# Half-size attention state and tile pairs added before the layernorm sums, in an FFN-attention-FFN kernel

## The edit

1. Paired sums. For 42 blocks of x and 14 of y, VectorE adds tiles 0 to 3 to tiles 4 to 7, once for the squares and once for the values, and the sums' matmuls take 4 tiles instead of 8. In FFN steps the sums stand behind the third K tile instead of the first; in attention behind the K projection instead of ahead of Q, x's at the fourth head pair instead of the fifth.
2. Compact state. State and scaled state keep only the diagonal blocks (64 columns per sequence, not 128). The output from the state comes first and the one from scores last; both output products and the update are done by 64x64 or 128x64 tiles.
3. First step. The second x is loaded after half of the receptance weights, and its sums stand between the receptance matmuls.
4. With these, the order of ScalarE's and VectorE's work around the layernorms.

```diff
+def paired(L):
+    return lx(4) <= L <= lx(F2 - 1) or L >= lx(F2 + 2)
...
-    hst = at("hst", NJ * TW, BF16, FW + 8 * KB)
+    hst = at("hst", NJ * HW, BF16, FW + 12 * KB)
...
             wload_rows("wkf", W[0]["wkf"], s_wk0)
+            wload_rows("wr", W[0]["wr"], s_wr0, (0, 1))
             xbload(1)
-            wload_rows("wr", W[0]["wr"], s_wr0)
+            wload_rows("wr", W[0]["wr"], s_wr0, (2, 3))
...
+            def pair_stats(L, sums):
+                if row_ops(L - 1) == 0:
+                    e.wait_ge(v_var, L)
+                else:
+                    e.wait_ge(a_rs, rows_done(L - 1))
+                e.wait_ge(v_pair, pairs_done(L))
+                for j in range(4):
+                    for g, ones in enumerate([onesneg, onesneg, onespos, onespos]):
+                        t = TW * (j + (4 if g < 2 else 0)) + HW * (g % 2)
+                        n = mm(PL[32 * g:32 * g + 32, 0:HW], ones[:], sums[:, t:t + HW],
+                               start=(j == 0), stop=(j == 3), tile_position=(0, 32 * g))
+                n.then_inc(t_stat, 1)
...
             def ffn(i):                                  # TensorE
                 for m in range(NJ):
                     ffn_k(i, m)
-                    if nxt and i != 1 and m == 0:
-                        xstats(i + 1)
+                    if nxt and i != 1 and m == 2:
+                        if paired(lx(i + 1)):
+                            pair_stats(lx(i + 1), xsq)
+                        else:
+                            xstats(i + 1)
...
             def outputs(N):
+                e.wait_ge(v_hp, N + 1)
+                for b in range(4):
+                    for hh in range(2):
+                        r = slice(64 * hh, 64 * hh + 64)
+                        i = mm(PY[r, 128 * b:128 * b + 128], hp[N % 3][r, 64 * b:64 * b + 64],
+                               q[N % 3][r, 128 * b:128 * b + 128], start=(b == 0), stop=False,
+                               tile_position=(64 * hh, 64 * hh))
+                i.then_inc(t_yo, 1)
...
                     for b in range(4):
-                        i = mm(PH[:, 128 * b:128 * b + 128], kT[N % 3][:, 128 * b:128 * b + 128],
-                               V[:, D * b + 128 * j:D * b + 128 * j + 128], start=(b == 0), stop=(b == 3))
+                        for hh in range(2):
+                            v0 = D * b + 128 * j + 64 * hh
+                            i = mm(PH[64 * hh:64 * hh + 64, 64 * b:64 * b + 64],
+                                   kT[N % 3][:, 128 * b + 64 * hh:128 * b + 64 * hh + 64], V[:, v0:v0 + 64],
+                                   start=(b == 0), stop=(b == 3), tile_position=(0, 64 * hh))
                     i.then_inc(t_h, 1)
-                e.wait_ge(v_hp, N + 1)
-                e.wait_ge(t_yi, N + 1)
+                e.wait_ge(v_st, 2 * N + 2)
+                e.wait_ge(t_yo, N + 1)
                 for b in range(4):
-                    i = mm(PY[:, 128 * b:128 * b + 128], hp[N % 3][:, 128 * b:128 * b + 128],
-                           q[N % 3][:, 128 * b:128 * b + 128], start=False, stop=(b == 3))
+                    for hh in range(2):
+                        v0 = D * b + 128 * j + 64 * hh
+                        i = mm(PY[64 * hh:64 * hh + 64, 128 * b:128 * b + 128], V[:, v0:v0 + 64],
+                               st[N % 2][hh][:, 128 * b:128 * b + 128], start=False, stop=(b == 3),
+                               tile_position=(0, 64 * hh))
...
+            def pair_squares(L, sums):                   # VectorE
+                e.tensor_tensor(sums[:, 0:2048], sums[:, 0:2048], sums[:, 2048:4096], ALU.add).then_inc(v_pair, 1)
+            def pair_sums(L, sums, src):
+                e.wait_ge(v_pair, pairs_done(L) - 1)
+                e.tensor_tensor(sums[:, 2048:4096], src[:, 0:2048], src[:, 2048:4096], ALU.add).then_inc(v_pair, 1)
...
             def ffn(i):                                  # VectorE
-                for j in range(3):
-                    mix_r(i, j)
+                if pairs:
+                    pair_x_squares(i + 1)
+                mix_r(i, 0)
+                if pairs:
+                    pair_x(i + 1)
+                mix_r(i, 1)
                 square_k(i, 0)
...
             def scale_h(N):
                 for b in range(4):
                     i = e.scalar_tensor_tensor(
-                        hp[N % 3][:, 128 * b:128 * b + 128].rearrange("p (h c) -> p h c", h=2),
-                        hst[:, TW * j + 128 * b:TW * j + 128 * b + 128].rearrange("p (h c) -> p h c", h=2),
-                        A2[:, s2_ + b:s2_ + b + 1],
-                        A1[:, s1_ + 2 * b:s1_ + 2 * b + 2].unsqueeze(2).to_broadcast([128, 2, 64]),
+                        hp[N % 3][:, 64 * b:64 * b + 64], hst[:, HW * j + 64 * b:HW * j + 64 * b + 64],
+                        A2[:, s2_ + b:s2_ + b + 1], A1[:, s1_ + b:s1_ + b + 1].to_broadcast([128, 64]),
                         ALU.mult, ALU.mult)
...
             def update_h(N):
-                    e.tensor_tensor(hst[:, tile(j)], PH[:, :], hp[N % 3][:], ALU.add).then_inc(v_h, 1)
+                    e.tensor_tensor(hst[:, HW * j:HW * j + HW], PH[:, 0:HW], hp[N % 3][:], ALU.add).then_inc(v_h, 1)
...
+                if j == 1 and 1 <= a < NG - 1:           # VectorE in attention, at the end of a head pair
+                    pair_y(a - 1)
+                elif j == 2 and not last:
+                    pair_x_squares(A0 + a + 1)
+                    pair_x(A0 + a + 1)
```

More of the change, by code:

```diff
@@ L53, in norm_at @@
         return ("y", a - 1)
-    return ("x", A0 + a + 1) if j == 4 else None
+    return ("x", A0 + a + 1) if j == 3 else None
 def xa_slot(z):
@@ L106, in row_ops, with pairs_done @@
     return 8 if lx(2) <= L <= lx(A0) or L >= lx(F2 + 2) else 1
+def paired(L):
+    return lx(4) <= L <= lx(F2 - 1) or L >= lx(F2 + 2)
+def pairs_done(L):
+    return 2 * sum(paired(n) for n in range(L + 1))
 def rows_done(L):
@@ L169, in build_program @@
     V = at("V", 4 * D, BF16, FW)
-    hst = at("hst", NJ * TW, BF16, FW + 8 * KB)
+    hst = at("hst", NJ * HW, BF16, FW + 12 * KB)
     o = FW + 16 * KB
-    hp = [at(f"hp{s}", TW, BF16, o + KB * s) for s in range(3)]
+    hp = [at(f"hp{s}", HW, BF16, o + KB * s) for s in range(3)]
     q = [at(f"q{s}", TW, BF16, o + KB * (3 + s)) for s in range(3)]
@@ L216, in build_program @@
     vecs = at("vecs", 64, F32, o + 512)
-    A1 = at("A1", 3 * 8, F32, o + 1056)
+    A1 = at("A1", 3 * 4, F32, o + 1056)
     wob = at("wob", 8, F32, o + 1152)
@@ L265, in build_program @@
     a_xsq = sem("x_squares")
+    v_pair = sem("tile_pairs_added")
     v_var = sem("var_row")
@@ L274, in build_program @@
     t_q, t_kk, t_g, t_vt, t_o = sem("mm_q"), sem("mm_k"), sem("mm_g"), sem("mm_vt"), sem("mm_o")
-    t_s, t_yi, t_h, t_y = sem("mm_S"), sem("mm_Y_intra"), sem("mm_H"), sem("mm_Y")
+    t_s, t_yo, t_h, t_y = sem("mm_S"), sem("mm_Y_state"), sem("mm_H"), sem("mm_Y")
     a_la, a_epos, a_eneg, a_A = sem("loga"), sem("exp_pos"), sem("exp_neg"), sem("chunk_decay")
@@ L319, in spread_rows @@
                     e.wait_ge(v_app, 4 * (F2 if kind == "x" else min(A0 + idx + 2, F2) + (idx == NG - 2)))
-                elif idx > A0 + 1:
-                    e.wait_ge(v_yn, 4 * (idx - A0 - 1))
                 for r, (row, a_row, out, s_out) in enumerate([(ems, a_ems, nm, s_nm), (eps_, a_ep_row, rs, s_rs)]):
+                    if c > 1:
+                        e.wait_ge(s_out, 16 * (c - 1))
                     e.wait_ge(a_row, by_rows(L))
@@ L325, in spread_rows @@
                     e.wait_ge(s_row[r], 16 * c)
+                    if kind == "x" and A0 + 1 < idx < F2:
+                        e.wait_ge((v_yc, v_yn)[r], 4 * (idx - A0 - 1))
                     e.dma_start(out=out[:], in_=d_rows[r].rearrange("h t -> (h t)").partition_broadcast(128)
@@ L358, in sync @@
             for N in range(NN):
-                ln = norm_at(N)
-                if ln:
+                ln, last = norm_at(N), N // NJ == NG - 1
+                if ln and last:
                     spread_rows(*ln)
@@ L366, in sync @@
                 e.dma_start(out=bt(kT[N % 3][:]), in_=k_[N % 3][:], transpose=True).then_inc(s_kt[N % 3], 16)
+                if ln and not last:
+                    spread_rows(*ln)
                 if N == NN - 4:
@@ L395, in wload, with wload_rows @@
                             in_=d_w[name].rearrange("(i p) e -> p i e", p=128)).then_inc(s, 16)
-            def wload_rows(name, dst, sems):
-                for c in range(4):
+            def wload_rows(name, dst, sems, parts=range(4)):
+                for c in parts:
                     e.dma_start(out=dst[:, 2 * D * c:2 * D * c + 2 * D].rearrange("p (i e) -> p i e", i=2),
@@ L583, in ffn_first @@
                             n.then_inc(t_k, 1)
-                xstats(1)
                 ffn_k(0, 6)
-                bcast_mean(lx(1))
                 ffn_k(0, 7)
-                bcast_rstd(lx(1))
                 for k in range(NJ):
```

(106 more changed lines are left out.)

## What the kernel has to compute

```python
# x: (32, 2048, 1024) f32; layernorm without gain; weights 1024 x 1024
def ffn(x):
    x_prev = shift_by_one_token(x)                 # zeros first
    xr = mu_r * x + (1 - mu_r) * x_prev
    xk = mu_k * x + (1 - mu_k) * x_prev
    return sigmoid(xr @ W_r.T) * (square(relu(xk @ W_k.T)) @ W_v.T)

def attn(x):                                       # 16 heads of 64
    q, k, v = x @ Wq.T, x @ Wk.T, x @ Wv.T
    a = sigmoid(x @ Wg.T)
    # per head: h = a_t[:, None] * h + k_t[:, None] * v_t[None, :];  y_t = q_t @ h
    return (layernorm(y) * gamma + beta) @ Wo.T

x = x + 0.5 * ffn(layernorm(x))
x = x + attn(layernorm(x))
x = x + 0.5 * ffn(layernorm(x))
```

## Baseline

| | |
|---|---|
| median of 3 runs | 2742.12 us (2741.18 to 2742.15) |
| profiled execution | 2741.43 us |
| its span, slowest core | 2739.9 us (cores 2733.4 to 2739.9) |
| granted TensorE clock of the cores | 0.996 to 0.998 |
| TensorE busy | 2669.9 us, 97% |
| VectorE busy | 2089.7 us, 76% |
| ScalarE busy | 1355.1 us, 49% |
| GpSimd busy | 222.9 us, 8% |

### Profiler output for the unedited kernel

The page is one execution under the profiler, slowest core; times in us unless marked ns, Lnnn a source line. Parts: engine busy times, 40 slices in busy tenths (PEclk is TensorE's granted clock), DMA queues, the critical chain, the costliest instruction groups (busy, mean ns, idle before and its releaser), DMA issues.

```text
span 2739.9 us, 53695 instructions; the slowest of 8 cores (2733.4 to 2739.9 us)
## 1 busy us (share of the span) xinstructions
PE 2669.9 (97%) x17164; PEld 1261.6 (46%) x17456; DVE 2089.7 (76%) x3574; ACT 1355.1 (49%) x2782; POOL 222.9 (8%) x372
## 2 busy tenths in 40 slices
PE   6999999999989999999999999999999999999998
PEld 2444444444444444444444444444444444444444
DVE  5777777777578877878887878887787777777775
ACT  3555455554544455444455444455444555455551
POOL 1000000000001101111101111101111000000000
PEclk9999999999999999999999999999999999999999
DMA  9746776574424233444233444233375444454442
GB/s 147 173 102 196 183 159 166 133 163 121 129 34 99 62 77 80 95 95 97 66 79 80 90 98 95 65 83 79 87 210 141 136 96 139 117 129 138 96 136 93
DMA packets 226676, 312.68 MB, mean 114 GB/s; under 512 B 79084, under 2 KB 135272, under 8 KB 225384
## 3 DMA queue, kind: packets, MB, share of 16 engines
q0 software_dynamic: 78720, 133.23, 24.8%
q1 hardware_dynamic: 147688, 176.01, 22.4%
HBM read 249.38 MB, written 109.12 MB: 131 GB/s over the span
## 4 chain that ended last, share of the span: by engine, by line
PE 94%; DVE 2%; issue 2%; DMA 1%; ACT 1%; DVEq 0%; SPq 0%; ACTq 0%; POOLq 0%
PE P L476 94%; DVE s_lam L1229 0%; DMA s_xres<-x 0%; DMA s_xb<-x 0%; DVE s_xb L1065 0%; DVE s_st L1273 0%; DVE s_xk L1091 0%; DVE s_la L1231 0%; DVE s_hp L1259 0%; DVE s_k L1246 0%; DMA s_nm<-row 0%; DVE s_xn L1129 0%; ACT s_la L952 0%; DVE s_U L1077 0%; ACT s_la L950 0%
## 5 line engine op out<-in xcount | busy, mean ns | idle before, releaser
L476 PE MATMUL P<-s_xk,s_W_wkf 128*128 128x512 bf16 x1985 | 448.1, 381 | 11.1 <-issue 5.0
L476 PE MATMUL P<-s_xr,s_W_wr 128*128 128x512 bf16 x2012 | 445.7, 379 | 3.1 <-ACT s_s L859 1.0
L476 PE MATMUL P<-s_kact,s_W_wvf 128*128 128x512 bf16 x2015 | 445.5, 379 | 1.8
L1111 DVE SCALAR_TENSOR_TENSOR s_tr<-P,s_s 128x512 bf16<-128x512 f32 x256 | 176.3, 691 | 208.9 <-PE P L476 198.9
L852 ACT ACTIVATE s_kr<-P 128x512 bf16<-128x512 f32 x256 | 149.5, 596 | 373.0 <-PE P L476 327.8
L476 PEld LDWEIGHTS P<-s_xr,s_W_wr 128*128 128x128 bf16 x2048 | 200.3, 98 | 242.0 <-issue 1.7
L476 PEld LDWEIGHTS P<-s_kact,s_W_wvf 128*128 128x128 bf16 x2048 | 200.3, 98 | 241.7 <-issue 1.1
L476 PEld LDWEIGHTS P<-s_xk,s_W_wkf 128*128 128x128 bf16 x2048 | 198.7, 98 | 244.9 <-issue 9.9
L476 PE MATMUL P<-s_xn,s_W_wk 128*128 128x512 bf16 x1024 | 243.3, 380 | 5.7 <-DVE s_xa L1308 2.2
L859 ACT ACTIVATE s_s<-P 128x512 bf16<-128x512 f32 x256 | 148.5, 598 | 198.2 <-PE P L476 197.8
L476 PE MATMUL P<-s_xn,s_W_wq 128*128 128x512 bf16 x993 | 236.6, 381 | 8.7 <-issue 4.9
(11 more groups left out here) (102 smaller groups left out, 3394.5 us busy)
## 6 DMA issues: line engine op xcount, KB each, us to landing
s_xres<-x SPq DMA_DIRECT2D x64, 1024.0 KB, 8.0
s_xb<-x POOLq DMA_DIRECT2D x94, 512.0 KB, 7.6
x<-s_xres SPq DMA_DIRECT2D x32, 1024.0 KB, 5.4
s_xa<-x POOLq DMA_DIRECT2D x128, 256.0 KB, 3.7
x<-s_xa POOLq DMA_DIRECT2D x128, 256.0 KB, 3.8
o<-s_xres SPq DMA_DIRECT2D x32, 1024.0 KB, 5.1
s_nm<-row SPq DMA_DIRECT2D x31, 128.0 KB, 3.0
s_rs<-row SPq DMA_DIRECT2D x31, 128.0 KB, 3.0
```

What stands on the lines that cost most here:

```text
L476: return e.matmul(*args, skip_group_check=True, **kw)
L1111: e.scalar_tensor_tensor(tr[:, tile(m % 2)], P[n % 6][:, :], 0.5, sg[phase(i)][:, tile(m)], ALU.mult, ALU.mult).then_inc(evF[n % 6], 1)
```

## Measured

Run time went down by 1.4%.

The changed kernel takes 0.9856 of the time before, 95% interval 0.9842 to 0.987: 2701.21 to 2704.56 us, about 39.5 us less than 2742.14. In six of its nine runs one die or both ran at a lower granted clock (the median of all nine is 2987.06 us), as happened in some runs of the kernel before too, and such runs are left out of every comparison. The profiled execution took 2702.35 us.

A forecast was written before the change was run, and what follows sets the result against it. The prediction took TensorE to bound the kernel throughout and summed 2742 - 26 (sums) - 6 (small products) - 3 (first step) + 2 (waits) = 2709 us, with 2694 to 2729 in eight of ten cases.

The forecast's parts named there:

- TensorE sets the end: Whole kernel: TensorE bounds it throughout, busy 2669.9 of 2739.9 us, with 94% of the chain that ended last its own.
- The size of a round: Layernorm sums on TensorE: four rounds fewer at 0.11 us, 0.43 to 0.5 us in each of 56 blocks, 26 us saved.
- a slower end: Full block of layernorm sums: eight rounds, one every 0.11 us, the end slower by no stated amount; 1.38 us in all.
- The small products: Attention's output products and state update on TensorE: 0.05 us saved in each of 128, 6 us in all.
- The state's relief of VectorE: Attention on VectorE: scaling shrinks some 0.07 us (four times), update 0.27; 4.3 us per eight head pairs against 4.8 of additions.
- The additions' cost: VectorE's two additions of 128x2048 per pair block: about 2.4 us per block; small waits may cost 2 us in all.
- The first step: Start of the kernel, TensorE's waits between 25 and 55 us, one of them for x's squares: 3 us saved.
- The way to slower: Additions delay bank evacuation over 2 us twice in 14 attention chunks, FFN blocks half a microsecond: 2775 us; slower 0.07.

## Afterwards

### Why the prediction was right, and which of its terms were off

**Main cause.** The kernel went from 2742 to 2702.5 us because 56 blocks of layernorm sums were cut from eight rounds of four small matmuls to four, on TensorE, which works almost without pause for the whole span. With the additions and the short blocks taken out of the changed kernel again, and nothing else, it took about 2737 us, 34.5 us more. The compact state is worth another 6: alone in the kernel before it gave 2734.6 us instead of 2741.0, and with the full-size state put back the changed kernel took 2708.85 us.

**TensorE sets the end: right.** It carries 94% of the chain that ended last before and 96% after, and 65 us more of VectorE's work cost about 2.6 us.

**The size of a round: too small for 42 of the 56 blocks.** The prediction took 0.43 to 0.5 us per block, four rounds at the 0.11 us at which the first ones follow each other, 26 us in all. That holds for the 14 blocks of y, which went from 0.99 to 0.55 us. The 42 blocks of x took 1.15 to 1.33 us before, 1.20 in the mean, and 0.55 after: 0.65 us each. Their first rounds do start 0.11 us apart, but the last three are followed by steps of 0.14 to 0.32 us, and a block of four has one such step, its last. The 56 blocks together are 33.5 us shorter, not 26. The trace of the kernel before had the wider steps in it (in one block the last round starts 0.93 us after the first, seven steps, not 0.77), and the prediction called them only "a slower end". Its 1.38 us for a whole block was also 0.22 too long, since the record of the next tile's first matmul is missing there; with it in place the block is 1.17 us. The concurrency itself agrees with the Trainium skill, "TensorE: Matmul & The Clock Gate", section "Part 3: Packing small matmuls — row/col tiling", by which matmuls in different tiles of the array run side by side and each adds some 4 ns: the four of a round start within 11 ns here in full blocks, and within 24 ns in the short ones.

**The small products: forecast 6 us saved on TensorE, found none.** The block of scores and three products has a median of 1.148 us before and 1.146 after. The update streams half the columns but took 0.22 us in eight instructions, where four of 128 columns took 0.24, and the output from the state took 0.33 us in eight, where four took 0.22. The mechanism failed. The 1.02 us that the prediction read for the three products is 0.80, as a record is missing there too.

**The state's relief of VectorE: its sizes right, its worth not seen.** Scaling fell from 346 to 278 ns and the update from 680 to 413, the 0.07 and 0.27 us forecast. The prediction booked this as a mere offset to the additions. But before the change VectorE already held TensorE back: twice in an attention step, behind the centring and behind the scaling of the next x, the K projection waited 0.15 and 0.28 us for a bank that VectorE was to read. On one core these waits come to 6.7 us before; with the compact state alone there are none, and in the changed kernel with the full state they are back with 7.1. So the forecast of 6 us was met, by luck, through another mechanism than the one named.

**The additions' cost: right.** 1.22 us each, 2.44 per block, against 2.4 forecast. The prediction saw the second one end just as TensorE comes to the block, and allowed 2 us for waits. The block comes 0.10 us late in each of 27 FFN steps, 2.6 us. The length also agrees with the Trainium skill, "VectorE: DVE Perf Modes", section "What auto-detection actually checks", by which an addition of two tensors runs at double rate when all its tensors have 16 bits: from 1024 to 2048 columns an addition grows by 536 ns, 0.52 ns a column, while the state's update, which reads the fp32 bank, shrinks by 267 ns for 256 columns, 1.04 ns each.

**The first step: forecast 3 us, none shown in the kernel's time.** The wait for x's squares went, but a wait of 2.7 us for ScalarE's sigmoids took its place behind the second broadcast. The slow cores reach the first matmul of V about 2 us earlier than with the old first step, the quick ones no earlier, and with the old first step the changed kernel took 2699.9 to 2705.2 us, the same within its spread.

**The way to slower did not come.** It had VectorE holding back the banks by over 2 us twice in each of 14 steps of attention. In the middle of attention, from 800 to 1900 us, no matmul of core 5 starts more than 0.45 us after the one before it. The additions stand at the ends of head pairs that have no O tile to add. The compact state gives back their time, but is not what keeps that way closed: with the full-size state the kernel took 2708.85 us.

The sum, redone with what was measured: 33.5 for the blocks, 2.8 for the step saved where a block stands directly ahead of the scores (which the prediction did not have), 6.5 for VectorE's waits, less 2.6 for the late blocks, 0 for the small products and 0 to 2 for the first step: 40 to 42 us, counted on one core, against 39.5 measured on the slowest. The forecast of 33 came out low because of the rounds and the saved step; the small products and VectorE's waits cancel, and the first step was put too high.

### What to carry to other kernels

Where TensorE has no pause, take short matmuls out of it even if VectorE pays more for that: here 2.44 us on VectorE bought 0.44 to 0.67 us on TensorE in the mean of each kind of block, 56 times, for 2.6 us of late blocks in all, as VectorE had the time at that place. Price a block of small matmuls from its first start to the first start behind it, on a core with all its records, and not from the distance of its first rounds; and add the blocks up, since a median over two kinds hides one of them. When an engine off the path gets lighter, look for waits of some tenths of a microsecond at the rotating banks; they recur, and no group of the page names them.

### What was not expected of the hardware

In full blocks of x the distance between rounds of four 256-column matmuls is 0.11 us for the first five or six and 0.14 to 0.23 us after, 0.32 in some. In the 14 blocks of y it stays at 0.11 us through all eight rounds. The matmuls have the same shapes. In the kernel, each round of x's sums waits for two semaphores (the squares and the load of x) and each round of y's for one; whether that slows the later rounds was not tried and stays open. In the changed kernel four rounds, behind one wait for the additions, keep 0.11 us and only the last is followed by 0.21 to 0.23. Directly ahead of the scores, a full block of x takes 1.33 us in the mean and a short one 0.55.

Eight matmuls of 128x64 by 64 columns took about as long (0.22 us) as four of 128x128 by 128 columns (0.24 us): cutting the unused half away did not pay on TensorE.
